# ScalarE evicts the ternary product, and an accumulating DMA adds the residual in SBUF

**Trace summary.** One profiled execution on the slowest core, in us unless ns is written; L12 is line 12 of the kernel. 1 busy time (PEld: TensorE's weight loads), 2 busy tenths in 40 slices (PEclk: granted clock), 3 DMA queues, 4 the chain that ended last, 5 costly groups with the idle time before them and its releaser, 6 DMA issues.

```text
span 1181.8 us, 18566 instructions; the slowest of 8 cores (1154.6 to 1181.8 us)
## 1 busy us (share of the span) xinstructions
PE 1064.6 (90%) x5416; PEld 504.5 (43%) x5416; DVE 751.2 (64%) x1558; ACT 542.9 (46%) x1111; POOL 160.5 (14%) x295
## 2 busy tenths in 40 slices
PE   2699999799999999999999989999995639999996
PEld 1354444344444444444444444444442314444442
DVE  2668667788788788788788778788784401211111
ACT  2445522577576576477477566576564300000000
POOL 0100010111111111111111111201110102121111
PEclk9799999899999999999999999999997859999998
DMA  9787243858958958968888968957688998995541
GB/s 209 215 247 204 92 126 90 158 126 174 174 126 169 179 128 172 175 126 173 174 155 182 191 133 178 170 147 145 158 192 129 147 168 160 234 240 165 155 151 72
DMA packets 228435, 192.27 MB, mean 163 GB/s; under 512 B 184552, under 2 KB 184680, under 8 KB 226288
## 3 DMA queue, kind: packets, MB, share of 16 engines
q1 hardware_dynamic: 200112, 99.79, 44.5%
q0 software_dynamic: 28224, 91.28, 30.9%
HBM read 124.41 MB, written 43.55 MB: 142 GB/s over the span
## 4 chain that ended last, share of the span: by engine, by line
PE 72%; DVE 9%; DMA 7%; issue 7%; SPq 2%; ACT 1%; DVEq 0%; ACTq 0%; POOL 0%; POOLq 0%
PE ps_j L782 16%; PE ps_t L782 13%; PE ps_s L928 7%; PE ps_t L890 6%; PE ps_s L872 4%; PE ps_s L873 4%; PE ps_j L928 4%; PE ps_t L928 4%; PE ps_s L782 3%; DMA ptb<-es 3%; PE ps_j L890 3%; PE ps_s L768 3%; SPq L533 2%; DVE nmx L1153 2%; PE ps_j L906 2%
## 5 line engine op out<-in xcount | busy, mean ns | idle before, releaser
L1153 DVE TENSOR_REDUCE nmx<-ps_s 128x1 f32<-128x128 f32 (+15 forms) x128 | 165.0, 1289 | 66.3 <-PE ps_s L875 66.3
L1264 ACT ACTIVATE eg<-kpb,nmg,qp 128x128 bf16<-128x128 bf16 (+14 forms) x120 | 149.1, 1242 | 43.1 <-DVE es L1167 41.5
L872 PE MATMUL ps_s<-kT,qT 128*128 128x512 bf16 (+2 forms) x320 | 112.8, 353 | 32.2 <-ACT es L1277 31.0
L782 PE MATMUL ps_j<-xnT,qf 128*128 128x512 bf16 x528 | 119.3, 379 | 0.0
L782 PE MATMUL ps_j<-xnT,wq 128*128 128x512 bf16 x496 | 115.7, 388 | 0.0
L782 PE MATMUL ps_t<-xnT,qf 128*128 128x512 bf16 x496 | 113.2, 382 | 0.0
L1277 ACT ACTIVATE es<-ps_s,nmx 128x1024 bf16<-128x1024 f32 x64 | 71.4, 1115 | 89.2 <-DVE nmx L1153 73.0
L873 PE MATMUL ps_s<-kT,qT 128*128 128x512 bf16 (+2 forms) x320 | 109.5, 354 | 0.0
L1167 DVE TENSOR_TENSOR es<-es,eg 128x128 bf16<-128x128 bf16 (+15 forms) x128 | 92.9, 726 | 13.7 <-DVE es L1164 0.5
L782 PE MATMUL ps_t<-xnT,wq 128*128 128x512 bf16 x448 | 101.3, 379 | 0.0
L1282 ACT ACTIVATE es<-ps_s,nmx 128x128 bf16<-128x128 f32 (+3 forms) x64 | 47.5, 742 | 109.9 <-DVE nmx L1153 91.6
(11 more groups left out here) (224 smaller groups left out, 1733.7 us busy)
## 6 DMA issues: line engine op xcount, KB each, us to landing
xy<-XT SPq DMA_DIRECT2D x64, 256.0 KB, 4.6
y_dram<-xy POOLq DMA_DIRECT2D x64, 256.0 KB, 5.2
xt<-X SPq DMA_DIRECT2D x15, 1024.0 KB, 6.4
wf<-WF POOLq DMA_DIRECT2D x26, 512.0 KB, 7.8
yb<-y_dram SPq DMA_DIRECT2D x48, 256.0 KB, 5.7
OUTT<-yb POOLq DMA_DIRECT2D x48, 256.0 KB, 3.9
wq<-WQ POOLq DMA_DIRECT2D x32, 256.0 KB, 9.0
ao_dram<-ao POOLq DMA_DIRECT2D x56, 128.0 KB, 4.3
```

The source lines that it names most:

```text
L782: m = pe.matmul(o, weight(c), xnT[:, x:x + 512], start=c == 0, stop=c == NCH - 1)
L872: pe.matmul(o, q0, kT[:, k0:k0 + w], start=True, stop=False)
L1153: ve.reduce_max(nmx[s % 2][:], ps_s[:, b0:b0 + (s % NT + 1) * 128], AX.X, negate=True).then_inc(v_mx, 1)
L1264: ac.activation(e[:, 0:kl - 128], kpb[h % 2][:, 0:kl - 128], AF.Exp, bias=nmg[:, s:s + 1], scale=qp[:, s:s + 1], accum_out=sm[:, 3:4])
```

**Old kernel.**

| | before |
|---|---|
| median of 3 runs (lowest to highest) | 1181.45 us (1181.34 to 1183.54) |
| the profiled execution's own time | 1183.33 us |
| its span on the slowest core (core 5) | 1181.8 us |
| spans of the 8 cores | 1154.6 to 1181.8 us |
| mean granted TensorE clock, core 5 (0.96 is 96% of full speed) | 0.961 |
| busy, TensorE / VectorE / ScalarE / GpSimd | 1064.6 / 751.2 / 542.9 / 160.5 us |
| load of XT into `xy`, 64 of 256 KB, SyncE queue, to landing | 4.6 us median |
| store of `xy` to `y_dram`, 64 of 256 KB, GpSimd queue, to landing | 5.2 us median |

**Reference program.**

```python
def reference(x, Wq, Wk, Wv, Wo, head_scales, weight, bias):   # x: 8 x 2048 x 2048, f32
    xn = layernorm(x)
    return x + attention(xn, Wq, Wk, Wv, Wo, head_scales) + ternary_ffn(xn, weight, bias)

def ternary_ffn(x, weight, bias):
    threshold = 0.7 * mean(abs(weight), axis=-1)
    q = where(weight > threshold, 1.0, where(weight < -threshold, -1.0, 0.0))
    return x @ q.T + bias

def attention(x, Wq, Wk, Wv, Wo, head_scales):
    # 8 heads of 256 share 2 key/value heads; rope; causal.
    # Two softmaxes per head: of q.k/16, and of qp*kp ("geo": one number per query
    # and one per key); the head is their mix by head_scales; then @ Wo
```

**Modification.** Before, SyncE loads a block of XT into one of three `xy` tiles ahead of the F job's end; VectorE adds product, bias and `xy` in one instruction; GpSimd's queue stores the tile. Now ScalarE writes the product plus bias to `xy`, between its geo exponentials and its score exponentials of the slot; GpSimd issues a DMA that reads the block of XT and adds it to the tile in SBUF; and one slot later, once that DMA has landed, it issues the store. There are four `xy` tiles instead of three. The tile lent to the output projection's first blocks is `xy3` instead of `xy0`. To make room, the f32 mask `maskG` is dropped (VectorE's `gd` instruction reads the bf16 `maskS`), and several small tiles share memory with others or are joined.

```diff
-        _job(main_job(_s), "a" if main_job(_s)[0] == "Q" else "v")
+        _job(main_job(_s), "v" if main_job(_s)[0] == "O" else "a")
...
-        xy = [new(f"xy{k}", 512, F32) for k in range(3)]
+        NXY = 4
+        xy = [new(f"xy{k}", 512, F32) for k in range(NXY)]
...
-        ye = [over("ye0", 512, F32, "raw0"), xy[1], xy[2], xy[0]]
+        ye = [over("ye0", 512, F32, "raw0"), xy[1], xy[2], xy[3]]
...
 # SyncE
-            def load_xT(k):
-                _, o, tb = F_LIST[k]
-                if k >= 3:
-                    sp.wait_ge(d_y[k % 3], 16 * (k // 3))
-                sp.dma_start(out=xy[k % 3][:],
-                             in_=ap["XT"][o * 128:(o + 1) * 128, tb * 512:(tb + 1) * 512]
-                             ).then_inc(d_x[k % 3], 16)
...
                 elif k < 4:
-                    sp.wait_ge(d_y[k % 3], 16 * len([n for n in range(len(F_LIST)) if n % 3 == k % 3]))
+                    sp.wait_ge(d_y[k % NXY], 16 * len([n for n in range(len(F_LIST)) if n % NXY == k % NXY]))
...
-                key = main_job(s)
-                if key and key[0] == "F" and F_NO[key] + 1 < len(F_LIST):
-                    load_xT(F_NO[key] + 1)
...
 # GpSimd
             def store_y(k):
                 _, o, tb = F_LIST[k]
+                gp.wait_ge(d_x[k % NXY], 16 * (k // NXY + 1))
+                gp.dma_start(out=y_dram[o * 128:(o + 1) * 128, tb * 512:(tb + 1) * 512],
+                             in_=xy[k % NXY][:]).then_inc(d_y[k % NXY], 16)
+
+            def add_x(k):
+                _, o, tb = F_LIST[k]
                 copied(gp, JOB[F_LIST[k]])
-                gp.dma_start(out=y_dram[o * 128:(o + 1) * 128, tb * 512:(tb + 1) * 512],
-                             in_=xy[k % 3][:]).then_inc(d_y[k % 3], 16)
+                gp.dma_start(out=xy[k % NXY][:],
+                             in_=ap["XT"][o * 128:(o + 1) * 128, tb * 512:(tb + 1) * 512],
+                             accum_op=ALU.add).then_inc(d_x[k % NXY], 16)
...
             for s in range(NSLOT):
+                if s >= 2 and main_job(s - 2) and main_job(s - 2)[0] == "F":
+                    store_y(F_NO[main_job(s - 2)])
                 if s >= 1 and main_job(s - 1) and main_job(s - 1)[0] == "F":
-                    store_y(F_NO[main_job(s - 1)])
+                    add_x(F_NO[main_job(s - 1)])
...
 # VectorE
-            def f_copy(key):
-                _, o, tb = key
-                n = JOB[key]
-                k = F_NO[key]
-                ve.wait_ge(d_x[k % 3], 16 * (k // 3 + 1))
-                ve.wait_ge(p_job, n + 1)
-                ve.scalar_tensor_tensor(xy[k % 3][:], jbank(BANK[n]), bias[:, o:o + 1], xy[k % 3][:],
-                                        ALU.add, ALU.add).then_inc(v_job, 1)
...
-                                        qp[:, u:u + 1], maskG[:], ALU.mult, ALU.add).then_inc(v_gd, 1)
+                                        qp[:, u:u + 1], maskS[:], ALU.mult, ALU.add).then_inc(v_gd, 1)
...
-                if s >= 1 and main_job(s - 1) and main_job(s - 1)[0] == "F":
-                    f_copy(main_job(s - 1))
...
 # ScalarE
+            def f_copy(key):
+                _, o, tb = key
+                n = JOB[key]
+                k = F_NO[key]
+                if k >= NXY:
+                    ac.wait_ge(d_y[k % NXY], 16 * (k // NXY))
+                ac.wait_ge(p_job, n + 1)
+                if k < NXY:
+                    ac.wait_ge(v_q, 5 * len(EARLY))
+                ac.activation(xy[k % NXY][:], jbank(BANK[n]), AF.Identity, bias=bias[:, o:o + 1]).then_inc(a_job, 1)
...
+                if s >= 1 and main_job(s - 1) and main_job(s - 1)[0] == "F":
+                    f_copy(main_job(s - 1))
                 if s < NU:
...
                     ac.wait_ge(v_mx, s + 1)
```

More of the change, by code:

```diff
@@ L47, in host_constants @@
     d["maskS"] = m.astype(bfd)
-    d["maskG"] = m.astype(np.float32)
     return d
@@ L297, in build_program @@
     inp("maskS", [128, 128], BF16)
-    inp("maskG", [128, 128], F32)
     ap["OUTT"] = nc.dram_tensor("OUTT", [C, T], F32, kind="ExternalOutput").ap()
@@ L355, in build_program @@
         maskS = new("maskS_sb", 128, BF16)
-        maskG = new("maskG_sb", 128, F32)
-        hs = new("hs_sb", H, F32)
+        hs = over("hs_sb", H, F32, "gd1")
         hs2 = new("hs2", 2 * H, F32)
         bias = new("bias_sb", NCH, F32)
-        bst = [new(f"bst{k}", 24, F32) for k in range(2)]
-        st = [new(f"st{k}", 8, F32) for k in range(2)]
+        bst = [over(f"bst{k}", 24, F32, "gd0", 96 * k) for k in range(2)]
+        st = [over(f"st{k}", 8, F32, "gd0", 192 + 32 * k) for k in range(2)]
         thr = new("thr", 2, F32)
@@ L365, in build_program @@
         nmg = new("nmg", H * NT, F32)
-        tqa = new("tqa", 4, F32)
-        tqb = new("tqb", 4, F32)
+        tqs = new("tqs", 8, F32)
+        tqa, tqb = tqs[:, 0:4], tqs[:, 4:8]
         cm = new("cm", 2 * NT * H, F32)
         sums = [new(f"sums{k}", 8, F32) for k in range(2)]
-        nmx = [new(f"nmx{k}", 1, F32) for k in range(2)]
+        nmx2 = new("nmx2", 2, F32)
+        nmx = [nmx2[:, 0:1], nmx2[:, 1:2]]
         wv = over("wv", NCH * 512, BF16, "pt")
@@ L430, in build_program @@
         d_qf = sem("d_qf")
-        d_x = [sem(f"d_x{k}") for k in range(3)]
-        d_y = [sem(f"d_y{k}") for k in range(3)]
+        d_x = [sem(f"d_x{k}") for k in range(NXY)]
+        d_y = [sem(f"d_y{k}") for k in range(NXY)]
         d_pt = [sem(f"d_pt{k}") for k in range(4)]
@@ L490, in _ @@
                 if tt == 8:
-                    for dst, src in ((dirs, "dirs"), (maskS, "maskS"), (maskG, "maskG"), (hs, "HS"), (bias, "BIAS")):
+                    for dst, src in ((dirs, "dirs"), (maskS, "maskS"), (hs, "HS"), (bias, "BIAS")):
                         sp.dma_start(out=dst[:], in_=ap[src][:]).then_inc(d_const, 16)
@@ L516, in _ @@
             turn_tern(0)
-            load_xT(0)
             sp.wait_ge(d_kp, 16)
@@ L542, in load_ye @@
                 elif k < 4:
-                    sp.wait_ge(d_y[k % 3], 16 * len([n for n in range(len(F_LIST)) if n % 3 == k % 3]))
+                    sp.wait_ge(d_y[k % NXY], 16 * len([n for n in range(len(F_LIST)) if n % NXY == k % NXY]))
                 else:
                     sp.wait_ge(d_eo[k % 4], 16 * (k // 4))
-                sp.wait_ge(d_y[f % 3], 16 * (f // 3 + 1))
+                sp.wait_ge(d_y[f % NXY], 16 * (f // NXY + 1))
                 sp.dma_start(out=ye[k % 4][:],
@@ L828, in _ @@
                 if tb == 0:
-                    pe.wait_ge(d_const, 16 * 5)
+                    pe.wait_ge(d_const, 16 * 4)
                 o = open_job(JOB[("KP", tb)])
@@ L1053, in _ @@
                     ternary(o, k)
-            ve.wait_ge(d_const, 16 * 5)
+            ve.wait_ge(d_const, 16 * 4)
             hs2v = hs2[:].rearrange("p (a b) -> p a b", b=2)
@@ L1073, in qp_copy @@
                 ve.tensor_copy(qp[:, cols], o[:, 0:4]).then_inc(v_qp, 1)
-                ve.scalar_tensor_tensor(tqa[:], o[:, 0:4], -1.0, cmv[:, 0, 4 * tb:4 * tb + 4, h],
+                ve.scalar_tensor_tensor(tqa, o[:, 0:4], -1.0, cmv[:, 0, 4 * tb:4 * tb + 4, h],
                                         ALU.mult, ALU.mult).then_inc(v_qp, 1)
-                ve.scalar_tensor_tensor(tqb[:], o[:, 0:4], -1.0, cmv[:, 1, 4 * tb:4 * tb + 4, h],
+                ve.scalar_tensor_tensor(tqb, o[:, 0:4], -1.0, cmv[:, 1, 4 * tb:4 * tb + 4, h],
                                         ALU.mult, ALU.mult).then_inc(v_job, 1)
                 copied(ve, n)
-                ve.tensor_tensor(nmg[:, cols], tqa[:], tqb[:], ALU.min).then_inc(v_qp, 1)
-            def f_copy(key):
-                _, o, tb = key
-                n = JOB[key]
-                k = F_NO[key]
-                ve.wait_ge(d_x[k % 3], 16 * (k // 3 + 1))
-                ve.wait_ge(p_job, n + 1)
-                ve.scalar_tensor_tensor(xy[k % 3][:], jbank(BANK[n]), bias[:, o:o + 1], xy[k % 3][:],
-                                        ALU.add, ALU.add).then_inc(v_job, 1)
+                ve.tensor_tensor(nmg[:, cols], tqa, tqb, ALU.min).then_inc(v_qp, 1)
             def o_copy(key):
@@ L1152, in _ @@
                     b0 = s_banks(s)[0] * 512
-                    ve.reduce_max(nmx[s % 2][:], ps_s[:, b0:b0 + (s % NT + 1) * 128], AX.X, negate=True
+                    ve.reduce_max(nmx[s % 2], ps_s[:, b0:b0 + (s % NT + 1) * 128], AX.X, negate=True
                                   ).then_inc(v_mx, 1)
@@ L1276, in _ @@
                     if is_wide(s):
-                        ac.activation(es[s % 3][:, 0:1024], ps_s[:, 0:1024], AF.Exp, bias=nmx[s % 2][:],
+                        ac.activation(es[s % 3][:, 0:1024], ps_s[:, 0:1024], AF.Exp, bias=nmx[s % 2],
                                       accum_out=sm[:, 2:3]).then_inc(a_e1, 1)
-                        ac.activation(es[s % 3][:, 1024:kl], ps_s[:, 1024:kl], AF.Exp, bias=nmx[s % 2][:],
+                        ac.activation(es[s % 3][:, 1024:kl], ps_s[:, 1024:kl], AF.Exp, bias=nmx[s % 2],
```

(4 more changed lines are left out.)

**Estimate beforehand.** The prediction took TensorE to bound the attention stage. From 1181.5 us it took 10 us there (6 plus 4) and added 4 us for the later stretch: 1175.5 us, range 1163 to 1189.

**After the run.** New time over old: 1.0448, so slower.

The changed kernel took 1243.08 us (median of 4 runs, 1228.56 to 1247.64) against 1182.49 us for the kernel before: a ratio of 1.0448, with a 95% interval of 1.0327 to 1.0569. It is slower by about 4.5%, where a gain of 0.5% was forecast. The ratio is taken over the fast executions of both kernels alone, without those in which the cores of one die ran longer at a lower clock, so it is not the quotient of the two medians.

What follows compares the result with a forecast made beforehand.

Steps and rivals of the forecast that it cites:

- its idle time of some 27 us: Attention stage: TensorE busy 644.6 of 672 us, so no change there can return more than some 27 us.
- VectorE's relief: Attention stage: eviction off VectorE saves 0.75 us in each of 14 stalls, 10 us less a part taken back: 6 us.
- The 14 waits of TensorE: Attention stage: 18.9 us in which the scores wait for ScalarE's exponentials, themselves waiting for VectorE's row maximum.
- let ScalarE take the eviction at no cost: Attention stage: about 0.58 us per eviction fits ScalarE's 67.3 us idle in 55 waits for the row maximum.
- SyncE's waits of 60.6 us: Attention stage: SyncE's queue, also issuing transposes, waits for stores before XT loads; that goes, 4 us gained on transpose waits.
- the stretch after the last F job: 885 to 1005 us: last additions queue behind large attention-output loads, GpSimd's stores and early projection blocks wait: plus 4 us.
- its strongest way to the slower side: Slow additions block GpSimd; the crowded stretch grows 15 us or more against a gain of 8: about 1189 us; slower 0.26.
- The cost of the accumulation itself: Crowded stretch, 885 to 1005 us: additions take much longer than a plain load, as part of the slower case; no separate size.

**Why the prediction was wrong.**

The main cause is a load that the change delays. GpSimd issues its requests in the order of its program. At the end of each head, in slot 14, it has to load the second half (512 KB) of `wf`, the raw weights of a later ternary block. The change puts an addition, which waits for ScalarE's eviction of slot 13, ahead of that load; before, a store that waited for VectorE's earlier eviction stood there. The load is so requested 2.5 us later (9.49 us after slot 13's row maximum starts, before 6.95), and it shares the DMA engines with the transposes of the softmax weights of the head's last three blocks of queries (units 13 to 15), as do the late addition and the stores. SyncE's issue of unit 13's transpose takes 8.3 us in place of 3.5, ScalarE and TensorE wait for the transposes, and slots 0 to 2 of the next head take 23.4 us in place of 15.7: 6.0 us more idle time of TensorE and 1.7 us more busy time at a lower granted clock. Seven times 7.7 us is 54 us, of 55.7 us by which the mean span grew.

Three kernels show it. With that load alone moved ahead of the addition, the changed kernel's ratio fell from 1.045 to 1.016 and slots 0 to 2 took 18.7 us. With that load alone held back by 0.9 us, the kernel before took 1.019 times its time (1.010 to 1.029). With the addition of slot 13 and the two last stores of a head sent in the next head instead, which lets the load go out early too, the changed kernel took 1197.8 us, a ratio of 1.0065; at the six changes of head where they were moved slots 0 to 2 took 15.2 us, and at the seventh, where they were not, 24.0 us.

Point by point:

- The forecast took TensorE for the limit of the attention stage and its idle time of some 27 us for the most that could be gained. No run went against that bound, but it bounded only the gain. The same number says that the stage has little slack, and nothing in the sum asked what a DMA that comes later would cost.
- It gave 6 us for VectorE's relief, where VectorE is behind. The mechanism was right and the size near. The 14 waits of TensorE that it counted stand in slots 9 and 13 of seven heads, and in slot 13 TensorE idled for 0.7 us in place of 1.3. Slots 12 and 13 together fell from 13.7 to 12.5 us in each kernel in which ScalarE evicts and stayed at 13.7 in each in which VectorE does; slots 14 and 15 took 0.4 to 0.8 us of that back, which leaves 3 to 6 us in seven heads.
- It let ScalarE take the eviction at no cost, since it sat idle for the row maximum. That held for the exponentials of those slots, though the eviction took 0.67 to 0.68 us and not 0.58. But ScalarE evicts behind its geo exponentials, VectorE did it at the head of its slot. With VectorE evicting again and the additions kept, the load of weights came at 7.5 us in place of 9.5 and slots 0 to 2 took 18.6 us in place of 23.4. The place of an eviction within its engine's slot was a step that the forecast left out.
- It gave 4 us for SyncE's waits of 60.6 us ahead of the XT loads, which hold up the transposes behind them. This step failed as far as is known. The kernel before with those loads requested by GpSimd took 1.0072 times its time (1.0011 to 1.0134), so no gain showed; one that the waits cost again on GpSimd's queue is not excluded.
- It put GpSimd's blocking in the stretch after the last F job, at plus 4 us, and its strongest way to the slower side was the same there, at 15 us or more. GpSimd does wait for additions (254.7 us, 42 times, on the slowest core), but the place was wrong: from slot 3 of the last head to the end the changed kernel lost 1.1 us on the mean of the cores, and before slot 3 of the first head it gained 0.9 us. The loss recurs at the end of every head, where a weight load stands behind the wait and transposes are needed at once. This is the failed step that turned the sign: the order of requests on GpSimd's queue was read for one stretch and not for the whole head.
- The cost of the accumulation itself, which the slower side also named, is not the main cause. With a plain transfer in the addition's place the ratio was 1.032 (1.021 to 1.043) against 1.045 (1.033 to 1.057), and slots 0 to 2 took 23.5 us against 23.4. A share of about a per cent for it is neither shown nor excluded.

The Trainium skill ("DMA: Bandwidth & Descriptors", section "Queues, rings and completion order") says that each DMA engine serves the queues that have work in turn, a packet at a time. By that, neither queue goes ahead of the other. The traces agree with it in kind: a plain load on GpSimd's queue slowed transposes on SyncE's, and three of them took 14.9 us to issue at one such place with the load held back, 8.2 us in the kernel before. The packet order itself no run shows.

What stays open: the 3.0 us a head that were left after the load was moved ahead come from the late addition and the two stores, since at the six changes of head where these were moved as well they were gone, but how they divide between the three no run shows. How late the load may come is not shown either: requested 0.5 us later than before (XT loads on GpSimd's queue), slots 0 to 2 took 16.4 us, and 0.9 us later 19.9 us. And both kernels with the load moved ahead lost time in slots 3 to 11 of the late heads, up to 6.6 us in one head, for a reason that no run shows.

**What to carry to other kernels.**

A DMA that is put behind a wait on an in-order queue delays every request after it: list what follows it on that queue in each phase, and ask which other DMAs those will now meet. A load that nobody waits for yet can still be the costly one, if it lands among transposes that somebody waits for; request it first, before any wait. And an eviction has a time as well as a duration: moved to an engine with idle time, it may be done later, and whoever waits for it passes the delay on.

**What the runs showed of the hardware.**

- A 256 KB DMA that adds 128x512 f32 to a tile in SBUF held GpSimd's sequencer for 912 ns (median), the same as a plain transfer 542 ns, and made 144 packets for 80 (GpSimd's queue had 37440 packets with the 64 additions, 33344 with 64 plain transfers and 28224 with neither). Its time on the DMA engines was some 0.7 us longer, an estimate: the queue's share of the span came to 490.8 us with the additions and to 446.6 us with plain transfers, and the difference is divided by 64.
- A plain load beside DMA transposes slows them. The transposes of units 13 to 15 took SyncE 7.9 us to issue in the kernel before (means over cores and heads), 12.5 us when a 512 KB load was requested 0.9 us later, and 16.4 us in the changed kernel. At one place each it was 8.2, 14.9 and 19.5 us.
- TensorE's granted clock stayed at 1.00 through slots 0 to 2 in the kernel before. In the changed kernel, where TensorE idled for 6.3 us in these slots, it was 0.95, 0.81 and 0.77 in slots 0, 1 and 2 on the mean, and the same work took 17.2 us of busy time in place of 15.4.
- ScalarE's eviction of 128x512 from PSUM took 0.67 to 0.68 us with a bias for each partition and an f32 result, and 0.58 us for the copies without such a bias and with a bf16 result. Which of the two differences makes the 0.09 us no run tells.
